# Context tiles prepared inside the first slot pass, cross-attention weight products between the passes, and shorter hand-overs at three stage ends

## The chip, the cores and the metric

The kernel runs as one launch on the 8 cores of one Trainium2 chip. Each core gets all inputs and computes the output rows of its own 128 of the 1024 tokens; the host puts those rows first. The metric is the device time of the slowest core in microseconds, as the median of three executions. The profile is one further execution, of the slowest core (core 3).

## The reference, cut to what matters

```python
x = x + tanh(g_xattn[0]) * L0_xattn(layernorm(x), ctx)   # slot attention, 3 iterations
x = x + tanh(g_ffn[0])   * L0_ffn(layernorm(x))          # 64 experts of 64, top 8, and a shared one
x = x + tanh(g_xattn[1]) * L1_xattn(layernorm(x), ctx)   # 16 heads of 64
x = x + tanh(g_ffn[1])   * L1_ffn(layernorm(x))          # 8 dense experts of 512

def L0_xattn(slots, P):                 # slots 1024 x 128, P 6404 x 128
    Pn = rmsnorm(P, input_norm_w); k = Pn @ Wk.T; v = Pn @ Wv.T
    for _ in range(3):
        q = rmsnorm(slots, slot_norm_w) @ Wq.T
        attn = softmax(q @ k.T * 128**-0.5, axis=slots)          # over the 1024 slots
        attn = attn / (sum(attn, axis=context) + 1e-6)
        slots = gru_cell(attn @ v, slots, ...)
    return slots

def L1_xattn(x, context):               # x 1024 x 128
    c = layernorm(context) * ln_g + ln_b
    q, k, v = x @ Wq, split(c @ Wkv)    # 16 heads of 64
    return softmax(q @ k.T / 8) @ v @ Wo
```

## The kernel before, in words

The context is 6404 rows, held as 51 tiles of 128 rows (`UT`). Every one of the five stages is one block: a list of instructions for each engine, with a barrier between blocks. Nothing is planned at run time: the order on each engine is the order in which the code issues, and engines wait for one another by semaphores only.

`prologue` loads everything by SP's queue (x, four chunks of the context of 8, 12, 16 and 15 tiles, the slot weights, small vectors, four 512 KB weight matrices of the cross attention, the first experts' weights). It normalises x twice (plain rows to the slots, RMS-scaled rows to the first queries), takes statistics of every context tile (DVE, `stats`), roots (ACT, by Sqrt), scales the rows (ACT and POOL, `rows`), turns groups of four tiles on TensorE (`turn`), and splits each turned group into a half-precision high part (ACT, `highs`) and low part (DVE, `lows`). It also multiplies the slot weights together (`slot_wqk`, `slot_wvi`) and the cross attention's, per pair of heads (`join`: `wvo`, `wqk_heads`, and a constant row `o_const`).

`slot_attention` runs three passes over the 51 tiles. One step of a pass, for tile j: TensorE computes scores (six matmuls of 512 columns, L678 to L680) into one of two pairs of PSUM banks, three tiles ahead (`LEAD`); DVE takes the maximum (L941, `shift`); ACT the exponentials with their sum (L825, `exps`); DVE the reciprocal (L952) and the low part of the scaled values (L962, in `scaled`); ACT their high part (L831); POOL the low part of the exponentials (L917); TensorE sums values (24 matmuls of 129 columns, L701, L705, L712). Beside this each pass layer-norms some of the 51 tiles for the cross attention (`ln_high` on ACT, `ln_low` on POOL), turns them on TensorE (`turn_ln`) and copies them (`turned_ln`): 23, 23 and 5 tiles. The third pass needs only the core's own 128 slots as outputs, so its value part is three matmuls a step; there POOL makes the values' low part too (L907, L910). Each pass ends with the gates of the GRU cell; the next begins with the new queries (`SlotQueries`). Zero matmuls (`keep_awake`, L61, and the zeroing of the sums, L727) stand where TensorE would be idle: 10 after the gates, 9 before the next scores.

`first_ffn`, `cross_attention` and `second_ffn` follow. Each starts with `OwnNorm`, where TensorE runs 9 zero matmuls ahead of the turn (L61, L1074). The cross attention begins with the queries of 16 heads in five groups (`queries`, L1459) between matmuls whose maxima DVE takes (L1473, L1605), and ends with a copy of the last sums (L1558) for four matmuls (L1487).

Of the kernel before, what the change touches and what calls it, by code (L numbers as in the profile page):

```python
# [6 lines left out]
FP32 = mybir.dt.float32  # L7
# [79 lines left out]
def build(nc, a, out):  # L87
    with ExitStack() as stack:
# [29 lines left out]
        k.ld_x, k.ld_small, k.ld_slot_w, k.ld_w0, k.ld_join = (k.sem(f"ld_{n}") for n in ("x", "small", "slot_w", "w0", "join"))  # L118

        with ExitStack() as l0:  # L120
# [10 lines left out]
            with ExitStack() as pro:  # L131
                prologue(k, pro, a, q)
            with ExitStack() as at:
                slot_attention(k, at, q)
# [11 lines left out]
CHUNKS = [(0, 8), (8, 20), (20, 36), (36, UT)]  # L146
# [63 lines left out]
def prologue(k, scope, a, q):  # L210
# [3 lines left out]
    nc, ps = k.nc, k.ps  # L214
    w = k.slot_w
    wq, wk, wv = (w[:, D * n:D * n + D] for n in range(3))
    wih = w[:, 3 * D:6 * D]
    wqv_t = k.sb("slot_wqv_t", [P, 2 * D], FP32, scope)
    x_st = k.sb("n0_stats", [P, TT, 6], FP32, scope)
    x_mv = k.sb("n0_mv", [P, TT, 2], FP32, scope)  # L220
    x_sc = k.sb("n0_scale", [P, 2, TT], FP32, scope)
    x_rt = k.sb("n0_root", [P, 2, TT], FP32, scope)

    x_ms = k.sb("n0_mean_squares", [P, TT], FP32, scope)
    x_rs = k.sb("n0_rms_scale", [P, 3, TT], FP32, scope)
    st = k.sb("ctx_stats", [P, UT, 6], FP32, scope)
    mv = k.sb("ctx_mv", [P, UT, 2], FP32, scope)
    msq = k.sb("ctx_msq", [P, 2, UT], FP32, scope)
    root = k.sb("ctx_roots", [P, 2, UT], FP32, scope)
    recips = k.sb("ctx_root_recips", [P, 2, UT], FP32, scope)  # L230
    rms_v = k.sb("ctx_rms_v", [P, UT], FP32, scope)
    mask = k.sb("row_mask", [P, 1], FP32, scope)

    free = k.n_rows[:, :, :, :].rearrange("p t a d -> p (t a d)").bitcast(FP32)
    wq_t, wk_t, wv_t, wo, xn = (free[:, INNER * n:INNER * (n + 1)].rearrange("p (c d) -> p c d", d=D) for n in range(5))
    xr = free[:, 5 * INNER:5 * INNER + TT * D].rearrange("p (i d) -> p i d", d=D)
    wvo_sum = k.sb("wvo_sum", [P, D], FP32, scope)
    bias_b = wqv_t[:, 0:TO]
# [21 lines left out]
    def joined(which, r):  # L261

        return [(odd, slice(DH * odd, DH * odd + DH), JOIN[which][r] + odd) for odd in range(2)]

    def on_pool(j):

        return j % 5 in (1, 3)
# [1437 lines left out]
```

## Time and profile before

| | us |
|---|---|
| median of three runs (lowest to highest) | 848.71 (847.68 to 849.27) |
| the profiled execution | 848.4 |
| its span on core 3, the slowest | 846.7 |
| spans of the eight cores | 840.4 to 846.7 |

Busy time on core 3: PE 809.7 us (96%), DVE 551.5 (65%), POOL 493.4 (58%), ACT 473.8 (56%). PE's busy time holds the zero matmuls, and matmuls are pipelined, so that start-to-start distances are the better measure. The DMA engines moved 18.37 MB, nearly all before 48 us and again near 465 to 490 us.

### The profile page before, as it was taken

The numbers are of one execution on the slowest core, as the hardware profiler recorded it, in microseconds if no ns is written. First come the engines' busy times: TensorE is split into PE (matmuls) and PEld (weight loads), VectorE is DVE, ScalarE is ACT, GpSimd is POOL, SyncE is SP. The second block draws the span as 40 slices with busy tenths as digits, with TensorE's granted clock in tenths as the row PEclk, the third lists the DMA queues.
The fourth block names the chain that finished last, engine by engine and source line by source line (L and its number), as shares of the span: only waits on it lengthen the run. The fifth ranks groups of instructions, "written<-read, shape, count | busy, mean of one in ns | idle before, by whom it ended". The sixth has DMA issues, their size and how long they took to land. (4 is left out here: it accounts for less than half of the span.)

```text
span 846.7 us, 16680 instructions; the slowest of 8 cores (840.4 to 846.7 us)
## 1 busy us (share of the span) xinstructions
PE 809.7 (96%) x6147; PEld 491.8 (58%) x6147; DVE 551.5 (65%) x1247; ACT 473.8 (56%) x959; POOL 493.4 (58%) x584
## 2 busy tenths in 40 slices
PE   3689999999999999999998999999999999999998
PEld 1557777774677777645444667555444444444458
DVE  5867777785777777679995387873765376421133
ACT  4865666666556666579997545335333433444441
POOL 3448888871788888338884036445445544555520
PEclk9999999999999999999999999999999999999999
DMA  8900000000000000000001600000000000000000
GB/s 211 293 17 2 2 2 2 2 1 1 2 2 1 2 2 2 2 0 2 1 2 59 241 2 2 0 1 1 1 1 1 1 0 2 1 1 1 0 1 4
DMA packets 11265, 18.37 MB, mean 22 GB/s; under 512 B 944, under 2 KB 10672, under 8 KB 10800
## 3 DMA queue, kind: packets, MB, share of 16 engines
q1 hardware_dynamic: 11184, 17.32, 6.8%
q8 instruction: 48, 0.79, 0.4%
q14 instruction: 33, 0.27, 0.1%
HBM read 17.25 MB, written 0.07 MB: 20 GB/s over the span
## 5 line engine op out<-in xcount | busy, mean ns | idle before, releaser
L1583 POOL TENSOR_TENSOR x_exps_lo<-x_exps 128x512 f16<-128x512 f32 (+2 forms) x204 | 171.0, 841 | 181.0 <-ACT x_exps L1567 141.4
L1567 ACT ACTIVATE x_exps<-ps 128x512 f32<-128x512 f32 (+2 forms) x255 | 130.2, 512 | 181.0 <-PE ps L1500 180.5
L917 POOL TENSOR_TENSOR slot_exps_lo<-slot_exps 128x1024 f16<-128x1024 f32 (+1 forms) x102 | 189.0, 1853 | 61.7 <-ACT slot_exps L825 61.6
L941 DVE TENSOR_REDUCE slot_mx<-ps 128x1 f32<-128x1024 f32 x153 | 185.8, 1214 | 7.2 <-PE ps L680 5.9
L825 ACT ACTIVATE slot_exps<-ps,slot_nb 128x1024 f32<-128x1024 f32 x153 | 168.6, 1102 | 11.2 <-DVE slot_nb L944 9.9
L1605 DVE TENSOR_REDUCE run_max<-ps 128x1 f32<-128x512 f32 (+1 forms) x208 | 130.5, 666 | 51.8 <-PE ps L1473 49.6
L831 ACT ACTIVATE slot_vh<-ctx_rows,slot_rec 128x129 f16<-128x129 f32 x153 | 61.6, 403 | 106.3 <-DVE slot_rec L952 106.3
L678 PE MATMUL ps<-slot_qh,ctx_rms_t_hi 128*128 128x512 f16 x302 | 115.5, 383 | 3.3 <-ACT slot_exps L825 3.1
L679 PE MATMUL ps<-slot_ql,ctx_rms_t_hi 128*128 128x512 f16 x302 | 115.4, 382 | 0.0
L680 PE MATMUL ps<-slot_qh,ctx_rms_t_lo 128*128 128x512 f16 x302 | 115.3, 382 | 0.0
L962 DVE SCALAR_TENSOR_TENSOR slot_vl<-ctx_rows,slot_rec,slot_vh 128x129 f16<-128x129 f32 x102 | 59.2, 580 | 54.2 <-ACT slot_vh L831 54.2
L1596 DVE TENSOR_TENSOR x_exps_lo<-x_exps 128x512 f16<-128x512 f32 (+1 forms) x51 | 33.3, 652 | 83.9 <-PE ps L1512 73.0
L1509 PE MATMUL ps<-x_exps,ctx_ln_rows 128*128 128x512 bf16 (+2 forms) x255 | 87.5, 343 | 0.0
L1510 PE MATMUL ps<-x_exps,ctx_ln_rows 128*128 128x512 bf16 (+2 forms) x255 | 87.1, 341 | 0.0
L1500 PE MATMUL ps<-q_shifted_hi,ctx_ln_t 128*128 128x512 f16 (+2 forms) x255 | 85.7, 336 | 0.0
L1512 PE MATMUL ps<-x_exps_lo,ctx_ln_rows 128*128 128x512 f16 (+2 forms) x255 | 85.3, 334 | 0.2 <-POOL x_exps_lo L1583 0.2
L1499 PE MATMUL ps<-q_shifted_lo,ctx_ln_t 128*128 128x512 f16 (+2 forms) x255 | 85.5, 336 | 0.0
L1498 PE MATMUL ps<-q_shifted_hi,ctx_ln_t 128*128 128x512 f16 (+2 forms) x255 | 85.3, 335 | 0.1
L705 PE MATMUL ps<-slot_vl,slot_exps 128*128 128x129 f16 x851 | 73.8, 222 | 1.4 <-POOL slot_vl L910 1.0
L701 PE MATMUL ps<-slot_vh,slot_exps 128*128 128x129 f16 x851 | 73.6, 222 | 0.1
L712 PE MATMUL ps<-slot_vh,slot_exps_lo 128*128 128x129 f16 x851 | 73.6, 221 | 0.0
L1473 PE MATMUL ps<-ctx_ln_t,q_hi 128*128 128x512 f16 (+1 forms) x208 | 69.3, 372 | 1.0 <-ACT q_hi L1546 0.5
(250 smaller groups left out, 1199.1 us busy)
## 6 DMA issues: line engine op xcount, KB each, us to landing
ffn_w<-in_ffn_w SPq DMA_DIRECT2D x1, 6144.0 KB, 22.2
ffn_w<-in_ffn_w SPq DMA_DIRECT2D x1, 4224.0 KB, 21.4
ctx_rows<-in_ctx SPq DMA_DIRECT2D x1, 1024.0 KB, 11.5
ctx_rows<-in_ctx SPq DMA_DIRECT2D x1, 896.0 KB, 10.1
ctx_rows<-in_ctx SPq DMA_DIRECT2D x1, 768.0 KB, 6.7
slot_w<-in_slot_w SPq DMA_DIRECT2D x1, 576.0 KB, 9.7
x_rows<-in_x SPq DMA_DIRECT2D x1, 512.0 KB, 6.5
ctx_rows<-in_ctx SPq DMA_DIRECT2D x1, 512.0 KB, 8.8
```

The source lines that it names most:

```text
L678: pe.matmul(o, k.pth[:, tile(j)], qh[:, half(h)], start=True, stop=False)
L679: pe.matmul(o, k.pth[:, tile(j)], ql[:, half(h)], start=False, stop=False)
L680: ins = pe.matmul(o, k.ptl[:, tile(j)], qh[:, half(h)], start=False, stop=True)
L825: act.activation(e[:, j % R, :].rearrange("p (h n) -> p h n", h=2), ps[:, b:b + 2, :], ACT.Exp, bias=nb[:, j % R, :], accum_out=sums[:, j ...
L917: pool.tensor_tensor(el[:, q, at], e[:, q, at], top(e[:, q, at]), ALU.subtract).then_inc(el_ready, 1)
L941: m_chain(dve.tensor_reduce(mx[:, q, :], ps[:, b:b + 2, :], AX.XY, ALU.max))
L1500: pe.matmul(o, k.n_t[:, j, 1, :], qh[:, b, w], start=False, stop=True).then_inc(s_ready, 1)
L1509: pe.matmul(o, k.n_rows[:, j, 0, :], eh, start=j == 0, stop=False)
L1510: pe.matmul(o, k.n_rows[:, j, 1, :], eh, start=False, stop=False)
L1567: act.activation(e[:, u % R, 0:w], ps[:, u % NSB, 0:w], ACT.Exp).then_inc(exp_done, 1)
L1583: pool.tensor_tensor(el[:, q, 0:w], e[:, q, 0:w], top(e[:, q, 0:w]), ALU.subtract).then_inc(pool_low, 1)
L1605: dve.tensor_reduce(runmax[:, h, g:g + 1], ps[:, bank(use), 0:keys], AX.X, ALU.max).then_inc(side_free, 1)
```

## The change

The `prologue` block is gone; its work is in a class `Opening` and a class `Joins`, both inside `slot_attention`'s single block.

- Ahead of the first pass only this is prepared: x, the slots' first queries and `slot_wqk`, statistics of 14 tiles, and the first group of four tiles turned; the second group is turned between the first two score steps. x is loaded in two transfers, its tiles 1 to 7 with seven rows of one partition in a row; the slot weights come in two transfers. Roots are Ln and Exp instead of Sqrt and reciprocal. TensorE starts with 24 zero matmuls, then 5, 4 and 3 more.
- Inside the first pass, in steps fixed by tables: DVE takes the statistics of the other 37 tiles (three tiles a step in steps 0 to 7, then one), between the reciprocal and the values' low part, and the low part of one turned group every fourth step; ACT scales one row tile a step and makes the groups' high parts; POOL does the small scaling arithmetic; TensorE turns groups 2 to 12 (steps 0, 5, 9, 13, ..., 41), the plain slots (steps 3 and 44) and computes `slot_wvi` (step 46).
- Of the layer-normed tiles, 20 are made in the first pass and 31 in the second; none is turned in the first, 43 in the second (one a step, steps 5 to 47) and 8 in the third. DVE's copy of a turned tile stands ahead of the values' low part.
- The weight products of the cross attention: after the gates of passes one and two, 3 zero matmuls and then two products, in place of 10 zero matmuls; copied by DVE and ACT. The sum over heads takes the place of the zero matmuls before the second pass's scores. The sums are now zeroed after the third score step of a pass (3, 3 and 1 matmuls). The matrices lie in the last 16 chunks of `w0`, whose own weights SP loads after the last product.
- End of the third pass: the values' low part of the last three tiles is made by DVE and not by POOL; the last values stand ahead of the last early gate; 6 zero matmuls after the gate instead of 10.
- `OwnNorm` has 8 zero matmuls instead of 9. The heads' queries stand singly or in twos between the first maxima. The last sums of the cross attention are copied in two halves, with 2 zero matmuls ahead instead of 4.

```diff
-CHUNKS = [(0, 8), (8, 20), (20, 36), (36, UT)]
+CHUNKS = [(0, 8), (8, 12), (12, 20), (20, 36), (36, UT)]
+class Joins:                                             # new
+    def product(self, pe, n):
+        which, r = self.ROUNDS[n]
+        lhs, rhs = (self.wv_t, self.wo) if which == "vo" else (self.wq_t, self.wk_t)
...
+        for s in range(INNER // P // 2):
+            c = r * (INNER // P // 2) + s
+            for odd, bank in enumerate(self.BANKS[n]):
+                at = slice(DH * odd, DH * odd + DH)
+                ins = pe.matmul(self.k.ps[:, bank, tile(s)], lhs[at, c, :], rhs[at, c, :], start=True, stop=True)
+        ins.then_inc(self.ps_ready, 1)
+class Opening:                                           # new, in place of prologue
+    HEAD = {0: 2, 1: 7}
+    TURNS = {0: 2, 5: 3, **{9 + 4 * n: 4 + n for n in range(G - 4)}}
+    SLOTS = {3: 0, 44: 1}
+    HEAD_STATS = 14
+    STATS = {**{n: (14 + 3 * n, min(17 + 3 * n, 36)) for n in range(8)}, **{8 + n: (36 + n, 37 + n) for n in range(UT - 36)}}
+    SQUARES, ROOTS, SCALES = {1: 2, 7: 3, 22: 4}, {2: 2, 8: 3, 23: 4}, {2: 2, 8: 3, 23: 4}
+    LN_SCALES = {1: 0, 3: 1, 5: 2, 10: 3, 25: 4}
+    WVI_STEP = 46
...
+    def vector_gap(self, dve, j):
+        if j == 0:
+            self.low(dve, 1)
+        elif j - 3 in self.TURNS:
+            self.low(dve, self.TURNS[j - 3])
+        if j in self.STATS:
...
+            self.stats(dve, lo, hi)
...
+    def tensor(self, pe):
...
+        keep_awake(k, pe, self.Q_BANK, 24)
...
+    def scalar_gap(self, act, j):
+        js = self.rows_at(j)
+        if js:
+            act.wait_ge(self.scaled, self.chunk_of(js[0]) + 1)
+            self.scaled_rows(act, js)
...                                                       # slot_attention, TensorE
                 def scores(j):
...
+                    if not it and j % GT == 0:
+                        pe.wait_ge(opening.low_done, j // GT + 1)
...
                 for j in range(LEAD):
                     scores(j)
+                    if not it and j == 0:
+                        opening.turn(pe, 1)
...
+                zero_sums()
+                if it == 1:
+                    joins.const(pe)
...
-                keep_awake(k, pe, GZ, AWAKE_GATES)
+                if own:
+                    keep_awake(k, pe, GZ, AWAKE_OWN)
+                else:
+                    keep_awake(k, pe, GZ, 3)
+                    pe.wait_ge(nz_ready, gates_before(it) + 1)
+                    joins.product(pe, 2 * it)
+                    pe.wait_ge(rh_ready, gates_before(it) + 2)
+                    joins.product(pe, 2 * it + 1)
...                                                       # slot_attention, DVE
                     if cut(j):
                         at = slice(0, cut(j))
                         dve.tensor_tensor(el[:, q, at], e[:, q, at], top(e[:, q, at]), ALU.subtract)
+                    if not it:
+                        opening.vector_gap(dve, j)
+                    elif j == 0:
+                        joins.dve_const(dve)
+                    turned_ln(ln_turn(it, j - 2))
                     dve.wait_ge(rec_ready, n0 + j + 1)
                     dve.wait_ge(vh_ready, n0 + j + 1)
...                                                       # cross_attention
-                act.activation(o_sum[:, 0:width(n)], ps[:, ACC + n % 2, 0:width(n)], ACT.Copy).then_inc(o_copied, 1)
+                parts = [slice(0, width(n))] if n < NG - 1 else [slice(0, SUM_HEADS * TO), slice(SUM_HEADS * TO, width(n))]
+                for at in parts:
+                    act.activation(o_sum[:, at], ps[:, ACC + n % 2, at], ACT.Copy).then_inc(o_copied, 1)
```

## Rows read from the trace of the kernel before

**Rows 1.** busy time by window; columns: window, length, PE, PEld, DVE, ACT, POOL busy, PEclk.

```profile
0.00:48.40 48.40, 24.94 (x163) 18.51 (x163) 32.88 (x191) 31.87 (x79) 16.38 (x37) 0.96 0.81 227
48.40:192.60 144.20, 142.54 (x1569) 103.20 (x1568) 110.22 (x229) 86.80 (x178) 115.59 (x97) 0.99 0.01 2
...
226.00:232.00 6.00, 6.00 (x62) 4.44 (x61) 4.38 (x9) 3.48 (x8) 5.15 (x5) 0.82 0.01 3
```

**Rows 2.** timeline, prologue, DVE, ACT, POOL; columns: start, length, engine, line, operation, count.

```profile
7.35 1.65 DVE L325 BATCH_NORM_STATS2 n_stats<-x_rows 128x6 f32<-128x128 f32 x8 [5.96 <-DMA x_rows<-in_x]
8.91 0.63 DVE L328 BATCH_NORM_AGGREGATE n_mv<-n_stats 128x2 f32<-128x6 f32 x8
...
38.37 2.48 DVE L384 SCALAR_TENSOR_TENSOR ctx_rms_t_lo<-ps,ctx_rms_t_hi 128x512 f16<-128x512 f32 x4
...
10.41 3.20 ACT L495 ACTIVATE ctx_ln_rows<-x_rows,n_scale 128x128 f32<-128x128 f32 x8 [0.47 <-DVE n_scale L331]
...
27.69 3.02 ACT L511 ACTIVATE ctx_rows<-ctx_rows,ctx_rms_v 128x128 f32<-128x128 f32 x10
...
16.56 3.46 POOL L311 TENSOR_SCALAR ctx_ln_rows<-x_rows,n_rms_scale 128x128 f32<-128x128 f32 x8
```

**Rows 3.** timeline, PE, prologue and the first score.

```profile
23.68 1.04 PE L428 MATMUL ps<-ident,ctx_rows 128*128 128x128 f32 x8
...
44.98 1.16 PE L436 MATMUL ps<-ctx_ln_rows 64*128 64x128 f32 x16
...
48.40 0.38 PE L678 MATMUL ps<-slot_qh,ctx_rms_t_hi 128*128 128x512 f16 x1
```

**Rows 4.** timeline, PE: first score matmul of three steps late in pass one.

```profile
176.35 0.38 PE L678 MATMUL ps<-slot_qh,ctx_rms_t_hi 128*128 128x512 f16 x1
...
179.14 0.38 PE L678 MATMUL ps<-slot_qh,ctx_rms_t_hi 128*128 128x512 f16 x1
...
181.80 0.38 PE L678 MATMUL ps<-slot_qh,ctx_rms_t_hi 128*128 128x512 f16 x1
```

**Rows 5.** groups by form, DVE, pass one; columns: form, count, busy us, mean ns, idle before.

```profile
L941 DVE TENSOR_REDUCE slot_mx<-ps 128x1 f32<-128x1024 f32 x51 | 61.9, 1214 | 4.3 <-PE ps L680 4.2
L962 DVE SCALAR_TENSOR_TENSOR slot_vl<-ctx_rows,slot_rec,slot_vh 128x129 f16<-128x129 f32 x51 | 29.7, 582 | 27.3 <-ACT slot_vh L831 27.3
L969 DVE TENSOR_SCALAR ctx_ln_t<-ps 128x256 f16<-128x256 f32 x23 | 9.5, 414 | 0.0
```

**Rows 6.** timeline, POOL and DVE, one step of pass one.

```profile
102.51 1.89 POOL L917 TENSOR_TENSOR slot_exps_lo<-slot_exps 128x1024 f16<-128x1024 f32 x1 [0.84 <-ACT slot_exps L825]
...
103.77 0.78 DVE L962 SCALAR_TENSOR_TENSOR slot_vl<-ctx_rows,slot_rec,slot_vh 128x129 f16<-128x129 f32 x1 [0.54 <-ACT slot_vh L831]
```

**Rows 7.** timeline, DVE and PE, between passes one and two.

```profile
202.00 0.70 DVE L1016 TENSOR_TENSOR ps<-ps,slot_exps_lo 128x512 f32<-128x512 f32 x1
...
204.16 1.02 PE L169 MATMUL ps<-slots_t,slot_wqk 128*128 128x512 f32 x2
```

**Rows 8.** timeline, ACT, DVE and PE, end of pass three and the stage after it.

```profile
452.32 0.74 ACT L831 ACTIVATE slot_vh<-ctx_rows,slot_rec 128x129 f16<-128x129 f32 x2
...
455.10 0.16 DVE L996 TENSOR_SCALAR slot_den<-ps 128x1 f32<-128x1 f32 x1 [2.48 <-PE ps L712]
...
458.99 0.29 DVE L1022 TENSOR_TENSOR slots_t<-ps,slot_exps 128x128 f32<-128x128 f32 x1
...
459.99 0.27 PE L796 MATMUL ps<-ident,slots_t 128*128 128x128 f32 x1
...
462.30 0.34 DVE L1067 TENSOR_SCALAR n_rows<-x_rows,n_sc 128x128 f32<-128x128 f32 x1
...
462.90 0.27 PE L1074 MATMUL ps<-ident,n_rows 128*128 128x128 f32 x1
```

**Rows 9.** timeline, cross attention: a first maximum, the last copy.

```profile
490.67 0.69 DVE L1605 TENSOR_REDUCE run_max<-ps 128x1 f32<-128x512 f32 x1 [0.41 <-PE ps L1473]
...
813.99 0.60 ACT L1558 ACTIVATE o_sum<-ps 128x512 f32<-128x512 f32 x1 [0.77 <-PE ps L1512]
```

More of the change, by code:

```diff
@@ L130, in build @@
             q = SlotQueries(k, l0)
-            with ExitStack() as pro:
-                prologue(k, pro, a, q)
             with ExitStack() as at:
-                slot_attention(k, at, q)
+                slot_attention(k, at, q, a)
         with ExitStack() as rest:
@@ L766, in _ @@
                             scores(j + LEAD)
-                        turn_ln(ln_tile(it, j - 2))
+                        if not it and (j in opening.TURNS or j in opening.SLOTS or j == opening.WVI_STEP or ln_turn(it, j) is not None):
+                            opening.bank_free(pe, j)
+                            if sum(step < j for step in LN_STEPS[0]):
+                                pe.wait_ge(nt_done, sum(step < j for step in LN_STEPS[0]))
+                            opening.tensor_step(pe, j)
+                        turn_ln(ln_turn(it, j))
                 if not own:
                     pe.wait_ge(nt_done, sum(LN_COUNT[:it + 1]))
+                    pe.wait_ge(opening.w_copied, 2)
                     gate(GH, 2, 1, True, True, True)
@@ L799, in _ @@
         def _(act):
+            opening.scalar(act)
             for it in range(NITER):
@@ L806, in _ @@
                     sq.highs(act, it)
+                    for odd in range(2):
+                        joins.act_copy(act, 2 * it - 1, odd)
                 def turned_ln(n):
@@ L880, in _ @@
         def _(pool):
+            opening.gpsimd(pool)
             for it in range(NITER):
@@ L930, in _ @@
             m_chain, g_chain = Chain(dve, m_dve), Chain(dve, g_dve)
+            opening.vector(dve)
             for it in range(NITER):
                 n0, own = it * UT, own_only(it)
+                if it == 1:
+                    dve.tensor_scalar(joins.bias[:, :], k.o_bias[:, :].to_broadcast([P, D]), 1.0, None, ALU.mult).then_inc(joins.bias_ready, 1)
                 if it:
+                    for odd in range(2):
+                        joins.dve_copy(dve, 2 * it - 2, odd)
                     for h in range(2):
@@ L1456, in _, with query @@
             pe.wait_ge(norm.ready, norm.use)
-            def queries(n):
-                for i, h in enumerate(HEAD_GROUPS[n]):
-                    ins = pe.matmul(ps[:, Q_BANK + n, tile(i)], k.wqk_h[:, h, :], k.xo_t[:, :], start=True, stop=True)
-                ins.then_inc(qk_ps, 1)
-            queries(0)
+            def query(h):
+                n = [h in hs for hs in HEAD_GROUPS].index(True)
+                ins = pe.matmul(ps[:, Q_BANK + n, tile(h - HEAD_GROUPS[n][0])], k.wqk_h[:, h, :], k.xo_t[:, :], start=True, stop=True)
+                if h == HEAD_GROUPS[n][-1]:
+                    ins.then_inc(qk_ps, 1)
+            query(0)
             def side(use):
@@ L1517, in _ @@
                 side(use)
-                if i >= NSIDE - 1 and i - NSIDE + 2 < NG:
-                    queries(i - NSIDE + 2)
+                h = 2 * (i - NSIDE) + 3
+                if NSIDE - 1 <= i and h < HEADS:
+                    query(h)
+                    if h + 1 < HEADS:
+                        query(h + 1)
                 elif i >= NSIDE:
```

786 lines of the change are left out of this document (456 added, 330 removed).

## The prediction, made before the changed kernel was run

> **What bounds the kernel now.** I read the busy times by window first. The whole prologue, 48.4 us, keeps PE busy for 24.94 us and no engine for more than 33; the first pass, 144.2 us, keeps PE busy for 142.54 [rows 1]. So the kernel is a chain of dependences up to the first score and TensorE's afterwards. The timeline of PE shows the first score at 48.40 [rows 3], and late in the pass steps that begin at 176.35, 179.14 and 181.80: 2.79 us with a layer-normed tile turned in it, 2.66 without, so one turned tile costs 0.13 on PE [rows 4]. DVE in the same pass is at 110.22 of 144.2, with three pieces in each step: the maximum (1.21), the reciprocal and bias, and the values' low part (0.58 on average, after 27.3 us of waiting for ACT's high part in all, 0.54 a step), and a copy of 0.41 for each turned tile [rows 1, 5].
>
> **The opening.** x has landed at 7.35 and its statistics end at 9.54; the first scale is there at 10.41 [rows 2]. Ln and Exp take the place of Sqrt and reciprocal, two operations for two, so I keep 10.4. From there the chain of the new code, with durations from [rows 2, 3]: three small operations (10.9), statistics of four context tiles at (1.65 + 0.63)/8 = 0.285 each (12.0), two small ones (12.3); the RMS-scaled rows, half on ACT at 0.40 and half on POOL at 0.43, with a 0.4 copy of the slot product between ACT's, ready at 13.2 and 14.3. A turn of four tiles is half of 1.04. DVE has four more tiles and the squares until 14.0, copies the turned halves (0.62, a quarter of the 2.48 of the low parts) by 14.7 and, after the roots and scales, 15.9. The query product of a half takes 0.9 (the same product took 1.02 with its tail [rows 7]); the first four rows are scaled beside it (0.30 on ACT, 0.43 on POOL), group 0 is turned by 16.8, the second query product is there by 17.7, ACT's high part and DVE's low part of it by 19.3, the first score tile by 20.0. Before, that tile ended at 48.40 + 1.3 = 49.7. That is 29.7 us; I take off 1.2 for hops between engines that the rows don't add up, and use -28.5. The ends: -31 if the hops cost nothing and x in two transfers lands 1.3 sooner (its transfers have longer rows; no row shows that), and -10 from the nearest row, the old code's own queries, which were ready at 38.4 when DVE went on to L384 [rows 2]. I stay near the upper end because what kept them back then, statistics of all 51 tiles and two weight products, is no longer ahead of them.
>
> **The first pass, on PE.** Out go 23 turned tiles at 0.13, -3.0. In come 11 groups of four f32 tiles at 0.52 (+5.7; the twelfth stands where PE waits for the first exponentials), two groups of slots (+1.0), `slot_wvi` (384 columns against 0.9 for 512, +0.7). Together +4.4. The other engines are hidden here if they fit: ACT gets 45 rows and 11 high parts, some 21 us, on 86.80 of 144.2 [rows 1]; POOL's 115.59 grow by small operations only.
>
> **The first pass, on DVE.** In come the statistics of 37 tiles (10.5) and 12 low parts at 0.62 (7.4), out 23 copies (9.5): the sum fits, the place doesn't quite. In steps 0 to 7 three tiles cost 0.86 where 0.54 was idle, so 0.3 us a step, or 2.5 in all; the low parts of steps 0 and 3 add 1.3, and the first steps also hold POOL's squares and scales, while PE's own additions of those steps (already counted) absorb about as much. I take +2.5. The ends are 0 and +8, the latter if at every low part after step 8 the excess over the idle 0.54 (0.62 + 0.28 - 0.54 = 0.36) were paid too, and the early steps' in full.
> One observation pulls the other way: in a step of this pass POOL's subtraction ran from 102.51 to 104.40 and DVE's low part, begun at 103.77, lasted 0.78 and ended at 104.55, though the same form's shortest is 0.34 [rows 6] and its mean is 0.58 [rows 5]. It ends with POOL, not with its own work, and then what stands ahead of it costs nothing until it fills that wait. The Trainium skill, "SBUF — State Buffer" (Who interferes with whom), says that a DVE instruction with two SBUF inputs and a GpSimd one that reads SBUF block each other for a whole instruction; the trace agrees with it here (0.58 on average against 0.34), and by it the term would be 0 instead of 2.5. Statistics and maxima have one SBUF input or none, and by that page are not held up.
>
> **The second pass.** 43 turned tiles instead of 23: +2.6 on PE. DVE's copy moves into the idle 0.54 and is 0.41, so it fits (0, or +0.1 a step if it meets its bank late, +4). ACT and POOL get eight tiles more, on engines that PE outruns.
>
> **Between the passes.** Before, ten zero matmuls end at 204.16, where the queries start [rows 7]. Now three end at 202.66; the product of the slots with the gate, which the first weight product waits for, ends at 202.70; two products of 1.1 each (16 records, 1.16 with the tail [rows 3]) end at 204.9. So the queries are 0.8 late, twice: +1.6. The weight matrices are loaded with the opening, as before. SP then waits for the last product before it loads the rest of `w0`, 2 MB at some 360 us that are needed near 470; nothing stands behind it on SP's queue but the next block's load, which starts at the barrier. The sum over heads takes the place of nine zero matmuls and is hidden. Zeroing the sums now stands after the third score step: 0.65, and 0.2 for the constant, before the second pass, less about 0.35 in which PE waited for the low part there; 0.1 before the third: +0.6 (0 to +1.1). In the first pass DVE is later than that anyway.
>
> **Ends of stages.** The last high part of pass three ends at 453.06; DVE's low part (0.35) and two matmuls let the sums be read at 453.85, not 455.10 [rows 8]: -1.25. Then the slots are ready at 459.28 and turned at 459.99 because ten zero matmuls are in front; with six it is 459.35: -0.65. The normalised rows are ready at 462.64 and turned at 462.90, thus -0.2 with eight, three times: -0.6. Single queries remove two waits of DVE for a maximum, 0.41 each [rows 9]: -0.7. The last copy in halves, 0.3 instead of 0.60: -0.3. Pass three turns 8 tiles instead of 5, and makes none; ACT and DVE bound it, and the two cancel: 0.
>
> **Sum.** -28.5 + 4.4 + 2.5 + 2.6 + 1.6 + 0.6 - 1.25 - 0.65 - 0.6 - 0.7 - 0.3 = -20.3. The profiled execution took 848.4, so 828.1; the median of the runs is 0.3 above it: 828.4. A clock dip is left out: the granted clock was 0.82 at 226 to 232, some us into a pass [rows 1], and each pass will have one again.
>
> **Rivals.**
> - *The early steps cost nothing* (DVE's low part only ends with POOL's subtraction, above). For it: [rows 6]. Against it: POOL itself has more to do in steps 1 to 10. 828.4 - 2.5 = 825.9.
> - *DVE is the bound of the first pass*: gap work is added to every step. For it: 0.58 + 0.41 or more already stands behind a maximum of 1.21. Against it: 34 us of idle DVE in that pass. The term is 8 instead of 2.5: 833.9; with the copies of the second pass 0.1 late each, 837.9.
> - *The head is slower*: hops and small operations on four engines, one behind the other, add up; queries no sooner than 28. -20 instead of -28.5: 836.9.
> - *Slower than before*: the scores of every fourth tile now wait for `low_done` of their group. The chain of a group is four rows on ACT in four steps, the turn, the high part two steps later, the low part one step later, and scores run three tiles ahead, which leaves about one step. If ACT or DVE is late by over one step, PE stands still once for each of 11 groups. It decides from 20.3/11 = 1.85 us for each group; at 2.5 us the result is 828.4 + 27.5 = 855.9. For it: the thin margin. Against it: ACT waits about 1 us in each step, and a group is asked for only every 10.6 us.
> - *The change doesn't do what it says*: the work inside the pass drags the head's saving with it, as when the first step waits for the second group. Not more than 1 us by the rows, and inside the slow head's case.
>
> **How the numbers follow.** Forecast 0.57 (own range 825 to 832); early steps free 0.14; DVE the bound 0.13; slow head 0.11; slower by the groups' waits 0.05. The range 822 to 839 leaves out the last and the edges of the others. About 0.2% can be told from no change; all cases but the last are faster by far more: faster 0.94, same 0.01, slower 0.05.
>
> **What would show it.** The first score matmul on PE at 18.5 to 21 us (head); steps of about 2.66 us from step 9 on, with 0.5 more where a group is turned, and some 3.0 in steps 0 to 7 with PE idle ahead of the low part's matmuls; steps of 2.79 through the second pass; queries between the passes 0.8 later after the gates; the denominator of pass three one matmul step after ACT's last high part; no PE wait ahead of a score that DVE's low part of a group ends. The forecast is wrong if the first score comes after 25 us, or if the first pass, from first score to last value, takes more than 156 us or less than 147.

## The result: 26.8 us less where 20.3 were forecast

The changed kernel's profiled execution took 821.63 us (slowest core 819.9), the kernel before 848.4 (846.7). Over the timed executions the ratio is 0.9682, with a 95% interval of 0.9662 to 0.9703: 27.0 us less of 848.9, 25 to 29. The forecast was 828.4 with a range of 822 to 839, so the time lies just under its low end. In some executions of either kernel some or all cores run a stretch of 160 us of the last stage at a granted clock of 0.81, which costs 22 us; these are left out of every ratio (one of the six timed ones of the kernel before and four of the six of the changed one, whose median of all six is 842.88), and of an experiment's profile that holds such cores only what is outside that stretch is compared.

The first thing to look at is the spans of the cores, and of the kernel before as well, which I had not done closely. After (some of the eight):

```profile
core: us from the first to the last instruction, mean granted TensorE clock
...
core 1: 819.9 us, clock 1.000
...
core 3: 818.7 us, clock 1.000
core 4: 819.4 us, clock 1.000
```

Before:

```profile
core 0: 846.7 us, clock 0.992
...
core 3: 846.7 us, clock 0.992
core 4: 840.4 us, clock 0.998
```

After, eight cores lie within 1.4 us, all at full clock. Before, they lie 6.3 us apart. Core by core the change brings 21.0 us on core 4 and 28.0 on core 3: the first is within 0.7 us of the forecast, the second is not.

Core 4 of both kernels, cut at the first score matmul and the last denominator of each pass and then up to the end. The columns are the window, its length, busy time of PE, PEld, DVE, ACT and POOL with counts, the granted clock, the DMA share and GB/s. After:

```profile
0.00:17.55 17.55, 14.04 (x57) 6.17 (x57) 10.24 (x61) 7.78 (x21) 5.70 (x23) 1.00 0.78 187
17.55:169.99 152.44, 149.42 (x1600) 108.28 (x1600) 129.32 (x305) 107.81 (x248) 126.34 (x144) 1.00 0.14 39
185.64:334.38 148.74, 146.81 (x1633) 106.50 (x1630) 123.24 (x261) 92.00 (x191) 122.50 (x113) 1.00 0.01 2
350.39:431.11 80.72, 79.67 (x487) 40.41 (x486) 77.06 (x183) 77.54 (x165) 58.56 (x122) 1.00 0.04 15
431.11:819.40 388.29, 379.41 (x2219) 208.44 (x2218) 200.89 (x374) 167.04 (x323) 171.87 (x207) 1.00 0.05 17
```

Before:

```profile
0.00:45.69 45.69, 24.46 (x163) 18.51 (x164) 32.54 (x191) 31.59 (x79) 16.47 (x37) 0.96 0.87 241
45.69:190.83 145.14, 143.48 (x1587) 103.78 (x1585) 111.68 (x237) 87.37 (x181) 115.98 (x97) 1.00 0.01 2
206.36:351.52 145.16, 143.51 (x1587) 103.71 (x1585) 112.98 (x238) 87.47 (x181) 116.36 (x97) 1.00 0.01 2
367.05:450.08 83.03, 81.50 (x486) 40.23 (x485) 76.83 (x180) 77.91 (x165) 66.15 (x138) 1.00 0.01 1
450.08:840.40 390.32, 381.81 (x2231) 209.15 (x2229) 201.11 (x374) 166.37 (x321) 172.17 (x207) 1.00 0.05 17
```

| stage, core 4 | before | after | difference | forecast |
|---|---|---|---|---|
| up to the first score | 45.69 | 17.55 | -28.1 | -28.5 |
| first pass | 145.14 | 152.44 | +7.3 | +6.9 |
| last denominator to first score | 15.53 | 15.65 | +0.1 | +0.8 |
| second pass | 145.16 | 148.74 | +3.6 | +3.1 |
| last denominator to first score | 15.53 | 16.01 | +0.5 | +0.8 |
| third pass | 83.03 | 80.72 | -2.3 | -1.15 |
| last denominator to the end | 390.32 | 388.29 | -2.0 | -2.25 |
| sum | 840.4 | 819.4 | -21.0 | -20.3 |

That core 4 agrees so well is partly luck. The forecast started from core 3's first score, 48.40 [rows 3], and let the new one come at 19.9; core 4's came at 45.69 before, 2.7 us earlier, and at 17.55 after, some 2.3 us earlier, and the two differences cancel in the first line of the table.

The stages after the first score take the same time on every core to 0.1 us, in every profile of this document, unless the clock is lowered in them (the first pass alone varies by up to 1 us where an experiment alters the new opening). What differs between cores is when the first score comes: 45.5 to 49.8 us before, 16.6 to 18.1 after. Before, cores 0 to 3 have something more, which [rows 1] shows for core 3: a stretch at a granted clock of 0.81 near 225 us and one near 829, and on cores 2 and 3 two further ones near 64 and 386. On core 0:

```profile
225.00:232.00 7.00, 7.00 (x74) 5.16 (x72) 5.01 (x10) 3.42 (x8) 5.84 (x5) 0.82 0.01 2
829.00:836.00 7.00, 7.00 (x57) 7.00 (x55) 2.08 (x4) 1.39 (x3) 0.00 (x0) 0.84 0.01 2
```

On core 3 the four stretches cost, by stages against core 4, 0.9 + 1.0 + 0.4 + 1.2 = 3.5 us, and its first score came 2.7 us later: 840.4 + 3.5 + 2.7 = 846.6, its span but for rounding.

The new opening, on the slowest core (DVE, then PE; x lands at 7.52):

```profile
7.52 1.65 DVE L439 BATCH_NORM_STATS2 n_stats<-x_rows 128x6 f32<-128x128 f32 x8 [6.04 <-DMA x_rows<-in_x]
...
16.70 0.75 DVE L468 SCALAR_TENSOR_TENSOR slot_ql<-ps,win_scaled,slot_qh 128x512 f16<-128x512 f32 x1 [0.26 <-ACT slot_qh L631]
17.37 0.68 DVE L527 SCALAR_TENSOR_TENSOR ctx_rms_t_lo<-ps,ctx_rms_t_hi 128x512 f16<-128x512 f32 x1
```

```profile
14.71 1.10 PE L566 MATMUL ps<-slot_exps,slot_wqk 128*128 128x512 f32 x2
...
16.12 1.02 PE L569 MATMUL ps<-slot_exps,slot_wqk 128*128 128x512 f32 x2
...
18.11 0.39 PE L819 MATMUL ps<-slot_qh,ctx_rms_t_hi 128*128 128x512 f16 x1 [0.31 <-DVE ctx_rms_t_lo L527]
```

The chain has the forecast's links and is a little shorter: the second query product ends at 17.1 (forecast 17.7), and the first score tile, begun at 18.11, about 1.3 later at 19.4 (forecast 20.0, and 21.2 with what I added for hops). In the first pass, where [rows 5] had 110.22 us of DVE, there is now this (form, count, busy us, mean ns, idle before):

```profile
L1137 DVE TENSOR_REDUCE slot_mx<-ps 128x1 f32<-128x1024 f32 x51 | 62.2, 1219 | 5.7 <-PE ps L821 4.3
L1163 DVE SCALAR_TENSOR_TENSOR slot_vl<-ctx_rows,slot_rec,slot_vh 128x129 f16<-128x129 f32 x51 | 34.8, 682 | 12.5 <-ACT slot_vh L1012 10.8
...
L527 DVE SCALAR_TENSOR_TENSOR ctx_rms_t_lo<-ps,ctx_rms_t_hi 128x512 f16<-128x512 f32 x11 | 7.4, 671 | 0.0
```

PE waits there for DVE's low part five times, 2.0 us in all, at 31.17, 34.20, 57.41, 91.48 and 100.69:

```profile
PE ps L849 <- DVE slot_vl L1163: 2.0, 5, 0.5
PE ps L819 <- ACT slot_exps L1006: 1.0, 1, 1.0
```

Four of the five (all but that at 34.20, of 0.19) have one thing in common: DVE's values' low part lasts 1.7 to 1.9 us there instead of 0.68 on average, and ends some 0.15 us after POOL's subtraction, which starts late, behind four to eight small scaling operations of POOL of 0.2 to 0.3 us each. None of the four low parts has a group's low part ahead of it in its step; only that at 34.20 has, and three statistics too. The one ahead of 91.48, POOL and DVE:

```profile
89.39 1.89 POOL L1104 TENSOR_TENSOR slot_exps_lo<-slot_exps 128x1024 f16<-128x1024 f32 x1
```

```profile
89.53 1.89 DVE L1163 SCALAR_TENSOR_TENSOR slot_vl<-ctx_rows,slot_rec,slot_vh 128x129 f16<-128x129 f32 x1 [0.54 <-ACT slot_vh L1012]
```

No experiment moved POOL's small operations, so that they set these waits is read from the rows and not shown by a run. No wait ahead of a score ends with a group's low part, except the first, of 0.3 us: the eleven waits of the losing rival never came.

### The profile page after: what moved, and what is told of

The parts are those of the page before. It is cut to its first block and busy times, and to the rows that moved or that the text cites. A ratio compares the mean times of both kernels' runs of the same rounds, so it can differ in the third digit from the quotient of the medians.

```text
span 819.9 us, 16778 instructions; the slowest of 8 cores (818.5 to 819.9 us)
## 1 busy us (share of the span) xinstructions
PE 800.5 (98%) x6145; PEld 486.6 (59%) x6145; DVE 559.1 (68%) x1214; ACT 474.1 (58%) x977; POOL 493.0 (60%) x616
## 5 line engine op out<-in xcount | busy, mean ns | idle before, releaser
L1163 DVE SCALAR_TENSOR_TENSOR slot_vl<-ctx_rows,slot_rec,slot_vh 128x129 f16<-128x129 f32 x102 | 65.4, 641 | 24.9 <-ACT slot_vh L1012 23.2
```

## The experiments

Stage times are read as in the table. Kernels with a name in "before" are edits of the kernel before, with "after" of the changed one.

In what follows the head is all that stands ahead of the first score, the join weights are the four 512 KB matrices of the cross attention, and half clock is TensorE at 1.2 GHz instead of 2.4.

**1 and 2. Is the difference clock, chance or work?** The kernel before once more, and with TensorE kept busy in the prologue:

```diff
+            keep_awake(k, pe, 0, 36)          # ahead of the first turn
+            keep_awake(k, pe, W_BANK, 12)     # ahead of the first product of the slot weights
+            keep_awake(k, pe, 6, 16)          # ahead of the join weights' first product
+            keep_awake(k, pe, SUM_BANK, 5)    # ahead of the sum over heads
```

> The kernel before, unchanged, for the clock and the span of each core in several executions. In its profiled execution the least disturbed core (core 4) took 840.4 us with the granted clock at 0.998, the slowest (cores 0 and 3) 846.7 at 0.992; cores 0 to 3 showed 0.81 at 225 to 232 us and again at 829 to 836. Clock theory (the 6.5 us by which the change brought more than forecast lie in lowered clock and a late head of the slowest core): every execution has cores at 0.992 to 0.998 and a slowest core 4 to 7 us above the least disturbed one, never eight cores at 1.000. Chance theory (the lowered stretches come and go with the chip's state): some executions show all cores at 1.000 and about 841. Work theory (it is a term that I sized wrongly, on every core): the cores lie close together and the differences of clock explain under 2 us.

> The kernel before with zero matmuls in the stretches of the prologue in which TensorE stood still (36 ahead of the first turn, 12 ahead of the first product of the slot weights, 16 ahead of the first product of the join weights, 5 ahead of the sum over heads); nothing else is changed. Theory that TensorE's idle stretches in the prologue bring the lowered clock, there and later: granted clock 1.000 on all cores, the slowest core at 840 to 842, so -5 to -6 us. Theory that they have nothing to do with the head: the stretches at 225 and 829 us stay at 0.81 and the time stays at 848 to 850. Between: only the half-clock stretches inside the prologue go, -1 to -3 us.

Neither came out as a theory said. The kernel before: ratio 1.0002, cores 841.5 to 847.2 us, and this time no stretch of 0.81 at all; every stage after the first score is 145.1, 15.5, 145.1, 15.5, 82.9 and 390.3 on all eight. The short stretches of 0.81 are chance: none of the fourteen profiles of the experiments has one, and the shortest stretch at 0.81 in them is of 20 us, in the last stage. But the slowest core was as slow as before, because its first score came at 52.6 (core 2: 47.0). Two ways to the same 847: on core 3 of the profile that I predicted from, a middling head and 0.81 stretches; here, a late head. Cores 2 and 5 on PE, where the first row's bracket is the wait for the transfer of the join weights. Core 2:

```profile
30.41 1.16 PE L436 MATMUL ps<-ctx_ln_rows 64*128 64x128 f32 x16 [1.53 <-DMA ctx_ln_rows<-in_wq_t]
31.51 1.97 PE L428 MATMUL ps<-ident,ctx_rows 128*128 128x128 f32 x16
...
46.98 0.38 PE L678 MATMUL ps<-slot_qh,ctx_rms_t_hi 128*128 128x512 f16 x1
```

Core 5, with its granted clock in the two windows behind:

```profile
34.28 2.08 PE L436 MATMUL ps<-ctx_ln_rows 64*128 64x128 f32 x16 [4.82 <-DMA ctx_ln_rows<-in_wq_t]
36.29 3.43 PE L428 MATMUL ps<-ident,ctx_rows 128*128 128x128 f32 x16
...
52.61 0.38 PE L678 MATMUL ps<-slot_qh,ctx_rms_t_hi 128*128 128x512 f16 x1
```

```profile
30.00:40.00 10.00, 5.72 (x38) 5.33 (x40) 6.71 (x46) 5.74 (x14) 2.96 (x6) 0.66 1.06 302
40.00:50.00 10.00, 8.14 (x77) 7.35 (x75) 5.45 (x10) 8.63 (x20) 2.18 (x4) 0.83 0.47 175
```

Core 5 got the join weights 3.9 us later, and behind the longer wait the same 16 matmuls took 2.08 us instead of 1.16 and the next group 3.43 instead of 1.97, at half clock. The wait cost its length and then, behind it, 2.4 us more for the same two groups. The zero matmuls of the second kernel did not mend it: ratio 0.9994 (0.9975 to 1.0013), first scores 47.1 to 52.4, still some microseconds at half clock on most cores, since other waits were left.

**3. The change without the zero matmuls of its opening** (`keep_awake` of 24, 5, 4 and 3 taken out):

> The changed kernel without the zero matmuls of its opening (24, 5, 4 and 3), so that TensorE stands still until the slot weights have landed and between the products. Idle-head theory: the clock is at half in the opening (the first score some 1 to 3 us later) and stretches of about 0.81 appear in the passes on some cores; the slowest core 4 to 7 us over 819.9. Theory of chance or of work: the first score 0 to 1 us later, all cores within 2 us of 820 and at 1.000 afterwards.

Ratio 0.9699 (0.9679 to 0.9719); first scores 17.7 to 19.3, slowest core 821.8, all at 1.000. So the zero matmuls are worth 1.9 us (1.2 of it between the latest first scores), and they are not why the lowered clock is gone: the idle-head theory falls.

**4. The late parts of the change alone**, on the kernel before (third pass's last low parts on DVE, fewer zero matmuls after the own gate and in the norms, single queries, halves):

> The kernel before with the late parts of the change alone: pass three's last low parts on DVE and its last values ahead of the gates, six zero matmuls instead of ten after the own gate, eight instead of nine in the three norms, queries of the cross attention one by one, two zero matmuls ahead of the last sums, the last sums copied in two halves. My terms for these add to -1.25 - 0.65 - 0.6 - 0.7 - 0.3 = -3.5. If they hold, the stretch from the last denominator of pass three to the end shrinks from 390.3 (core 4) to 388.05 and the last exponential-to-denominator stretch from 3.9 to 2.7, and the time by 3.5, clock apart. If instead the late parts brought the missing 6.5 us, this kernel gains 8 to 10. If the lowered clock belongs to the head alone, cores 0 to 3 keep their stretches of 0.81 here.

Ratio 0.9949 (0.9932 to 0.9966), -4.3 us with -2.9 to -5.8 in the interval. By stages: third pass 82.95 to 81.78 (-1.2), last denominator to the end 390.3 to 388.25 (-2.05). The terms hold, -3.2 against -3.5, and nothing of the missing 6.5 us is here.

**5. The kernel before without the wait for the join weights:**

```diff
+                lhs = rhs = stand_in          # slot weights, long landed; the products are left out
-            pe.wait_ge(k.ld_join, 16 * 4)     # and the same wait behind the last product
```

> The kernel before, with the products of the join weights (and the sum over heads) taken of the slot weights, which have long landed, so that TensorE's queue no longer stands behind the transfer of the join weights; the wait for that transfer is moved behind the last product. What the products give is left out of the reference's computation. In the run of the kernel before on this chip the first score matmul came between 47.0 (core 2, product begun at 30.41 after 1.53 us of waiting for the transfer) and 52.6 us (core 5, begun at 34.28 after 4.82, and at half clock behind it), while all later stages agreed to 0.1 us between cores; the slowest core is the one with the latest first score. Transfer theory: the first scores come at 43 to 46 on every core, within 2 us, and the time falls by 6 to 8 (842). Theory that the half clock and the other engines set the spread: first scores stay 4 to 6 us apart and the time falls by 0 to 3. Work theory (the missing 6.5 us lie in the passes): no change but the small one.

First scores at 45.6 to 48.5. The latest is 1.3 to 4.1 us earlier than in the six profiles of kernels with the old head and its wait (49.8, 52.6, 50.5, 50.5, 51.7 and 51.5), and the cores are 2.9 us apart instead of 4.3 to 5.6. In between: taking the wait for the transfer away takes about half of the spread.

**6 and 13. The change with that wait put in front of its first score, with the clock left to fall and with the clock kept up:**

```diff
             opening.tensor(pe)
+            keep_awake(k, pe, opening.XR_BANK, 64)     # in 13 only
+            pe.wait_ge(joins.loaded, 16 * 4)
```

> The changed kernel with one wait more: TensorE waits for the join weights ahead of the first score, as the kernel before did ahead of its products. Transfer theory: the first score comes at 30 to 35 us instead of 16.6 to 18.1, cores 3 to 5 us apart instead of 1.5, the slowest core decides, and the time rises by 14 to 17 (836 to 839); the passes later are as before to 0.2, but for a first pass a little shorter, since statistics and rows can run ahead. If the order of the loads costs nothing because they land early (by 25), the rise is under 9.

> The changed kernel with TensorE waiting for the join weights ahead of the first score, now with 64 zero matmuls (13.8 us) in that wait. Without them the first scores came at 28.7 to 33.7 us, the clock was at half for 13.7 to 17.1 us and the first pass took 153.9 to 155.1 instead of 152.45. If the first score waits for the transfer alone, it comes at the same times, still 3 to 5 us apart (or at 31.5 where the zero matmuls end later than the transfer), and only the half clock goes, with the first pass back at 152 to 152.5. If the half clock itself delays the first score and makes the spread, the first scores move together, within 2 us.

With the wait, first scores at 28.7 to 33.7, 4.9 us apart, and the slowest undisturbed core at 837.8 instead of 819.9 (+17.9); first pass 153.9 to 155.1. With the zero matmuls, first scores at 29.6 to 33.4 (some of the early ones end with the zero matmuls themselves, so the 3.8 us between them is a lower bound) and the first pass back at 152.3 on seven cores. Core 0 of 6, then of 13:

```profile
14.00:30.00 16.00, 2.74 (x11) 0.98 (x9) 4.01 (x16) 3.91 (x12) 6.41 (x19) 0.73 1.00 266
30.00:46.00 16.00, 14.28 (x103) 8.35 (x104) 11.29 (x34) 7.39 (x17) 7.79 (x13) 0.84 0.37 125
```

```profile
14.00:30.00 16.00, 16.00 (x73) 7.22 (x74) 4.23 (x16) 4.14 (x12) 6.69 (x19) 1.00 1.05 270
30.00:46.00 16.00, 14.58 (x128) 9.27 (x127) 13.20 (x41) 8.97 (x20) 9.77 (x14) 1.00 0.37 124
```

So a wait for a late transfer brings both costs here: it puts the cores at least 3.8 us apart by itself (1.5 without it), and the half clock behind it adds 1.6 to 2.8 us to the first pass. The landing differs from core to core and from execution to execution, and the metric takes the worst of eight.

**9. Both cures on the kernel before** (slot weights as stand-in, and zero matmuls of 36, 12, 10 and 5):

> The kernel before with both cures of the prologue: the products of the join weights are taken of the slot weights, so that TensorE waits for no transfer of the join weights (left out of the computation: the join weights' products), and zero matmuls stand in its waits (36, 12, 10 and 5). With the first cure alone the first score matmuls came at 45.6 to 48.5 us, with the second alone (and 16 more zero matmuls in the transfer's wait) at 47.1 to 52.4. If transfer and half clock together make the spread, they now come at 42 to 45 on every core, 2 us apart or less, with no stretch at half clock. If something else makes it (the context's transfers, the statistics of 51 tiles), they stay 3 us or more apart and later than 45.

First scores 47.2 to 49.6: only 2.4 us apart, but neither early nor free of half clock. Waits that I had not filled were left, the longest 3.14 us for DVE's low part of the query, and the clock fell behind that one. The cure was incomplete, and this one does not say what a head without any half clock would take. The 48 cores of the six profiles with the old head say more, though only as two things that go together: with no time at half clock ahead of the first score it comes at 46.0 on average (5 cores), with under 4 us of it at 47.7 (15), with about 7 at 49.1 (16), with about 10 at 50.9 (10); two more had 14 us of it and 49.1.

**7. The third pass** of the kernel before, with 24, 24 and 3 layer-normed tiles in the passes instead of 23, 23 and 5:

> The kernel before with 24, 24 and 3 layer-normed tiles made and turned in the three passes instead of 23, 23 and 5. My prediction set the third pass at 0 (5 made and turned against 8 turned, the two cancel). ACT-bound theory: a tile made and turned in the third pass costs ACT 0.48 + 0.37 us, so the stretch from its first score to the last denominator falls from 83.0 to 81.3, and passes one and two grow by 0.13 each (145.1 to 145.25). The prediction's own step: the third pass stays at 83.0.

Third pass 83.0 to 82.2, passes one and two +0.13 each. Two tiles fewer give 0.8, so the step "0" is wrong and ACT is not the simple bound either (1.7). DVE is: in the changed kernel its maxima start 1.40 and 1.60 us apart in turn, 3.0 for two steps, and ACT has 0.2 in every second step for what comes on top. The kernel before (form, count, busy, mean, idle before), where ACT made and turned five tiles:

```profile
L941 DVE TENSOR_REDUCE slot_mx<-ps 128x1 f32<-128x1024 f32 x50 | 60.5, 1210 | 0.0
...
L817 ACT ACTIVATE ctx_ln_rows<-ctx_rows,ctx_ln_m,ctx_ln_r 128x128 f16<-128x128 f32 x5 | 2.4, 481 | 0.0
...
L812 ACT ACTIVATE ctx_ln_t<-ps 128x256 f16<-128x256 f32 x5 | 1.9, 372 | 0.0
```

After, it turns eight and makes none:

```profile
L992 ACT ACTIVATE ctx_ln_t<-ps 128x256 f16<-128x256 f32 x8 | 3.0, 371 | 0.0
```

A copy of 0.37 fits beside DVE nearly free; 0.48 for making a tile does not. The third pass, from its first maximum to its last, took 76.2 us before and 74.7 after.

**8 and 14. Versions that the third pass points to**, with 48 tiles turned in the second pass and 3 in the third, and with 40 and 11:

```diff
-    LN_STEPS = ([], [s for s in range(5, 48)])
+    LN_STEPS = ([], [s for s in range(1, 49)])      # 8
+    LN_STEPS = ([], [s for s in range(5, 45)])      # 14, and every fourth step in the third pass
```

> The changed kernel with the tiles turned in steps 1 to 48 of the second pass, 48 of them, and 3 in the third (43 and 8 in the change). ACT-bound theory: the third pass gives back 5 x 0.37 = 1.9 us, the second pays 5 x 0.13 = 0.65: 1.2 us less, 0.9985 of the changed kernel, second pass 148.75 to 149.4, third 80.7 to 78.9. If the third pass is not bound by ACT: 0.65 us more. A turned tile in the first steps of the pass could also meet DVE's copy ahead of the low part: then up to 1 us more in the second pass.

> The changed kernel with 40 tiles turned in the second pass (steps 5 to 44) and 11 in the third, every fourth step (43 and 8, every fifth, in the change). In the third pass a turned tile cost nothing between 3 and 8 of them (steps of 1.40 and 1.60 us in turn, ten steps 15.0 us with two tiles turned or with none), in the second 0.13. If that goes on: second pass 148.75 to 148.35, third pass unchanged at 80.7, 0.4 us less. If ACT's slack in the third pass (0.2 us in two steps) is used up by a copy of 0.37 every fourth step, the third pass grows by up to 3 x 0.37 = 1.1.

By stages neither beats the change. In 8 the second pass takes 150.5 (+1.8), of which 1.3 is one wait in its first steps:

```profile
PE ps L867 <- DVE ctx_ln_t L1170: 1.3, 1, 1.3
```

and the third does not shrink (81.2). In 14 the second pass takes 148.45 (-0.3), the stretch behind it 15.8 (-0.2), and the third pass 81.3 (+0.6): 0.1 us more in all. In both the third pass holds one slip of DVE's rhythm of 0.57 us, at another step each time, that the change doesn't have; it comes in two parts in experiment 12 as well, which touches nothing there. What sets it off I can't say.

**10. Are the queries on the path between the passes?** Fourteen zero matmuls instead of ten after the gates of the kernel before:

> The kernel before with 14 zero matmuls instead of 10 after the gates of passes one and two: the queries' product starts 4 x 0.216 = 0.86 us later, as with the change's weight products (0.78). My step: the queries are on the path, so the stretch from the last denominator to the first score grows by 0.86 both times (15.54 to 16.4). The reading from the trace of after (15.65 and 16.01 instead of 15.54, though the queries stood 0.6 and 0.8 later): the mean squares of the slots and the roots arrive later than the queries, and the stretch grows by 0.1 to 0.5.

Both stretches grow by 0.45, and the pass behind each by 0.25: 0.7 of 0.86 is paid. In the change the queries stand 0.6 and 0.8 us later and the stretches grow by 0.1 and 0.5. My step (all of it) was too dear, in the change by more than half, and the reading that it is hidden too cheap.

**11 and 12. Does work ahead of DVE's low part cost anything?** Four statistics more in 24 steps of the old second pass; and the changed kernel with 14 tiles' statistics left out:

```diff
+                    if it == 1 and j % 2 and j < 48:     # 11
+                        for m in range(4):
+                            dve.bn_stats(spare[:, 4 * j + m, :], k.rows[:, j, 0:D])
+        few = lo >= self.HEAD_STATS and hi - lo == 3     # 12
         for j in range(lo, hi):
-            dve.bn_stats(self.st[:, j, :], self.k.rows[:, j, 0:D]).then_inc(self.stats_done, 1)
+            if not few or j == lo:                       # and bn_aggr in the same way
+                dve.bn_stats(self.st[:, j, :], self.k.rows[:, j, 0:D]).then_inc(self.stats_done, 3 if few else 1)
```

> The kernel before with four statistics of a context tile more (4 x 0.206 = 0.82 us on DVE) in each of 24 odd steps of the second pass, ahead of the value's low part, as the change puts its own into the first one. The second pass takes 145.12 us without. By the queue (0.54 us of idle time there, my step): (0.82 - 0.54) x 24 = +6.7, less what PE's lead takes up. By the rival (the low part only ends together with POOL's subtraction, so what stands ahead of it is free): 0, with the low part's own mean falling from 0.58 towards 0.35 in the odd steps.

> The changed kernel with the statistics of one tile instead of three in steps 0 to 6 of the first pass (those of 14 tiles are left out, and so is their effect on the result). If the early steps' statistics cost what I set (2.5 us), the first pass falls from 152.45 to 150 to 150.5; by the rival it stays within 0.3 of 152.45; by the waits that the trace of after shows in those steps (0.51 at 31.17 and 0.19 at 34.20) it falls by 0.7.

In 11 the second pass grew from 145.12 to 145.47: 0.35 us for 20.5 us of work on DVE. The low part's mean fell. Before, then with the statistics:

```profile
L962 DVE SCALAR_TENSOR_TENSOR slot_vl<-ctx_rows,slot_rec,slot_vh 128x129 f16<-128x129 f32 x51 | 30.6, 600 | 26.9 <-ACT slot_vh L831 26.9
```

```profile
L966 DVE SCALAR_TENSOR_TENSOR slot_vl<-ctx_rows,slot_rec,slot_vh 128x129 f16<-128x129 f32 x51 | 27.4, 536 | 13.7 <-ACT slot_vh L832 13.6
L963 DVE BATCH_NORM_STATS2 spare_stats<-ctx_rows 128x6 f32<-128x128 f32 x96 | 20.5, 276 | 0.0
```

The queue's sum (+6.7) is refuted, the rival (0) nearly right. The third pass, which holds none of the added statistics, took 83.25 instead of 82.95 on all cores as well; why, no run here shows, so the whole cost may be 0.65. The idle time ahead of the low part fell from 26.9 to 13.7 and its own time by 3.2. The Trainium skill, "SBUF — State Buffer" (Who interferes with whom), has a two-input DVE instruction and a GpSimd one that reads SBUF block each other and leaves a DVE instruction with one SBUF input alone; these numbers agree with it, though they also agree with plain idle time that PE's lead covers.
In 12 the first pass took 151.9 instead of 152.45: 0.5 us for 14 tiles in the early steps, where I had set 2.5 for 22. The first of the five waits shrank from 0.51 to 0.20, as POOL could start its small operations sooner, and the second, of 0.19, went; the other three stayed (0.3, 0.5 and 0.5).

## Why the forecast was wrong, step by step

- **The opening** (-28.5): the step that failed. Its starting point was wrong for the time of the slowest core, and its end was 1.8 us too late. I took core 3's first score, 48.40 [rows 3], as the kernel's. It is one draw. The time is that of the slowest of eight cores, and a head that waits for a transfer that lands some 4 us apart, and then runs at half clock, puts the latest core's first score at 49.8 to 52.6 in the six profiles, over 50 in five of them. From 52.6 the term is -34.5, and -34.5 + 7.3 + 0.1 + 3.6 + 0.5 - 2.3 - 2.0 = -27.3, which is what 847.2 (experiment 1) to 819.9 gives. My chain from x to the first score had the right links but was too long by 1.8: the first tile ended at 19.4 on the slowest core where I used 21.2, so the 1.2 us added for hops were not there, nor 0.6 of the rest.
- **"A clock dip is left out ... each pass will have one again"**: wrong. Core 3 had four stretches of 0.81, 3.5 us; experiment 1 and the change have none. In the execution that I predicted from they filled the place of the late head, which is why its span looked typical. The rest differs: near 64 and 386 us only cores 2 and 3 show it, and the changed kernel keeps PE busy for 98% of its span on the slowest core with all eight at 1.000.
- **How the 6.5 us add up.** Between the two profiled executions (846.7 to 819.9) the change brought 6.5 us more than forecast: 3.5 are the four stretches of 0.81, 1.8 the end of the opening's chain, and 1.1 what the other terms came out better in sum. From experiment 1 (847.2 to 819.9) it is 7.0: 4.2 are the late head (52.6 instead of 48.4), 1.8 the chain's end, 1.1 the other terms, which is 7.0 but for rounding.
- **First pass** (+4.4 on PE, +2.5 on DVE, 6.9 together): 7.3. A group costs 0.46 in four steps' time (11.1 us against 10.64), not 0.52; the waits for DVE are 2.0 us, near my 2.5, but for another reason, and so by luck: the early statistics are 0.5 of them (experiment 12), and nearly all of the rest stands where DVE's low part lasts until POOL's subtraction ends, which started late behind POOL's small scaling operations. The prediction had these at nothing ("POOL's 115.59 grow by small operations only").
- **Second pass** (+2.6, and +0.5 for the zeroing): 3.6. From the first low product of the pass to the last it is 2.2 us longer, so that the 20 tiles cost 0.11 each and not 0.13. Up to the first low product it is 1.4 longer: 0.4 ahead of the zeroing, where the second half of the queries comes later (PE waits 0.2 for its high part at 186.97), and some 0.9 for the zeroing and the constant, which stand in front of the first value products instead of in a wait:

```profile
192.13 0.81 PE L874 MATMUL ps<-zero_h 128*128 128x512 f16 x3
192.78 0.38 PE L176 MATMUL ps<-wvo_sum,join_bias 128*128 128x128 f32 x2
...
193.89 0.63 PE L849 MATMUL ps<-slot_vl,slot_exps 128*128 128x129 f16 x8 [0.28 <-DVE slot_vl L1163]
```

- **Between the passes** (+0.8 twice): 0.1 and 0.5. Experiment 10.
- **Third pass** (0 inside, -1.25 at its end, +0.1): -1.4 inside, +0.3 at its start, -1.2 at its end. "The two cancel" was not worked out: making costs, turning doesn't (experiment 7).
- **Ends** (-0.65, -0.6, -0.7, -0.3): right, -2.0 together. From the denominator to the turn of the slots it is 4.3 us where [rows 8] had 4.9, and 0.40 instead of 0.60 from the start of the norm's last row to its turn. The last high part ends 0.91 ahead of the denominator, not 2.04:

```profile
430.00 0.74 ACT L1012 ACTIVATE slot_vh<-ctx_rows,slot_rec 128x129 f16<-128x129 f32 x2
...
431.65 0.16 DVE L1207 TENSOR_SCALAR slot_den<-ps 128x1 f32<-128x1 f32 x1 [0.46 <-PE ps L856]
...
435.60 0.29 DVE L1233 TENSOR_TENSOR slots_t<-ps,slot_exps 128x128 f32<-128x128 f32 x1
...
435.94 0.33 PE L973 MATMUL ps<-ident,slots_t 128*128 128x128 f32 x1
...
438.71 0.33 PE L1285 MATMUL ps<-ident,n_rows 128*128 128x128 f32 x1
```

- **The range**: its low end lay 6.4 under the forecast. It held no case for the head of the slowest core, which a second profile of the kernel before would have shown, nor one in which the stretches of 0.81 don't come back.

## What to carry to other kernels

Read the spans of all cores before anything else, and if they differ, cut each core's time into stages: terms of a sum belong to stages that agree between the cores, and what the slowest core has on top is a term of its own. Take the same core's start and end for a stage, or two differences can cancel unseen. Taking a wait for a transfer out of a head that eight cores run at once brought more than the mean of it here: the worst landing went, and so did the half clock behind the wait (28.1 us ahead of the first score on core 4, 34.5 from the latest core of experiment 1).

## What was not expected of the hardware

Stretches of six to eight microseconds at a granted clock of 0.81, two of them on all four cores of a die at once and two on a pair of cores, came in one profile of the kernel before and not in the next, with 0.4 to 1.2 us lost each time. Statistics of 20.5 us put into the gaps of DVE cost 0.35 us in their pass. DVE's low part of 0.33 us took up to 1.89 us where it started just behind POOL's subtraction. And the same transfer let TensorE begin its first product 30.4 us into the execution on one core and 34.3 on another.
